# Graph network, second attention layer: gather, softmax and sums in one stage instead of three

**Trace summary.** The page is one execution under the profiler, slowest core; times in us unless marked ns, Lnnn a source line. Parts: engine busy times, 40 slices in busy tenths (PEclk is TensorE's granted clock), DMA queues, the critical chain, the costliest instruction groups (busy, mean ns, idle before and its releaser), DMA issues. The chain is left out here.

```text
span 2216.3 us, 29180 instructions
## 1 busy us (share of the span) xinstructions
PE 1332.0 (60%) x5777; PEld 904.3 (41%) x5777; DVE 1346.6 (61%) x2743; ACT 939.8 (42%) x2027; POOL 1305.9 (59%) x1279
## 2 busy tenths in 40 slices
PE   3999999999999617777730000177775444444442
PEld 2565566666656404455520000055453333333332
DVE  2799999989999675555520000389996544444443
ACT  1888888888888503333310000045553111111110
POOL 3677777777777204666657777100002777777776
PEclk8999999999999855555555555578876555555555
DMA  2455555565555521111101111022332222222221
GB/s 76 127 176 175 173 178 181 177 174 172 178 172 176 184 72 27 40 42 42 42 22 28 27 26 28 20 67 78 78 77 65 43 46 50 49 48 51 50 49 33
DMA packets 220028, 194.89 MB, mean 88 GB/s; under 512 B 134417, under 2 KB 145549, under 8 KB 219882
## 3 DMA queue, kind: packets, MB, share of 16 engines
q1 hardware_dynamic: 182362, 157.65, 23.7%
q0 software_dynamic: 37632, 36.89, 8.4%
HBM read 92.16 MB, written 111.09 MB: 92 GB/s over the span
## 5 line engine op out<-in xcount | busy, mean ns | idle before, releaser
L1586 POOL DMA_INDIRECT gx_a<-x_table,isrc_a x196 | 188.5, 962 | 357.8 <-DMA isrc_a<-srcx 298.4
L1141 POOL DMA_INDIRECT y_table<-xw,lasti x196 | 202.0, 1031 | 184.4 <-ACT xw L1172 131.7
L1228 PE MATMUL bank<-wts,msg_a 128*64 128x128 f32 x588 | 144.4, 397 | 269.2 <-DVE msg_a L1713 249.5
L627 POOL DMA_INDIRECT xe<-xs,isrc x196 | 205.2, 1047 | 122.9 <-issue 48.0
L1240 DVE TENSOR_TENSOR_SCAN run_a<-keep_a,run_a,bank 64x512 f32<-64x512 f32 x144 | 182.9, 1270 | 122.2 <-PE bank L1228 96.7
L627 POOL DMA_INDIRECT xe<-xt,idst x196 | 200.3, 1022 | 65.5 <-issue 65.5
L1596 POOL DMA_INDIRECT out<-orow_a,ilast_a x196 | 201.4, 1027 | 60.6 <-issue 56.5
L1318 POOL DMA_INDIRECT xw<-y_table,srci x196 | 185.5, 947 | 72.1 <-issue 62.4
L661 PE MATMUL bank<-a,wts 128*128 128x512 f32 x392 | 209.4, 616 | 22.5 <-ACT b L749 18.8
L1228 PEld LDWEIGHTS bank<-wts,msg_a 128*64 128x64 f32 x588 | 84.8, 159 | 322.5 <-issue 279.2
L829 DVE SCALAR_TENSOR_TENSOR b<-bank,col,b 128x512 f32<-128x512 f32 x196 | 145.9, 744 | 37.3 <-ACT b L755 36.1
(11 more groups left out here) (205 smaller groups left out, 3379.0 us busy)
## 6 DMA issues: line engine op xcount, KB each, us to landing
y_table<-yrow SPq DMA_DIRECT2D x98, 268.0 KB, 2.5
xT<-x SPq DMA_DIRECT2D x49, 512.0 KB
out<-orow SPq DMA_DIRECT2D x98, 256.0 KB
x_table<-x1row SPq DMA_DIRECT2D x98, 256.0 KB, 5.4
keep_a<-same_d SPq DMA_DIRECT2D x147, 128.0 KB
xd_d<-xe SPq DMA_DIRECT2D x98, 64.0 KB
ea_s<-ea SPq DMA_DIRECT2D x1, 6272.0 KB, 21.6
xd_a<-xd_d SPq DMA_DIRECT2D x49, 128.0 KB, 2.1
```

The costliest lines, as they stand in the source:

```text
L627: pool.indirect_dma_start(xe[s.odd][:, t, n * ROW:(n + 1) * ROW], None, rows, bass.IndirectOffsetOnAxis(ap=i[s.odd][:, t:t + 1], axis=0)). ...
L1141: pool.indirect_dma_start(v.y_table, bass.IndirectOffsetOnAxis(ap=v.lasti[:, t:t + 1], axis=0), v.xw[:, t, ROW2:2 * ROW2], None, bounds_ch ...
L1228: z = nc.tensor.transpose(bank[s.odd][0:C, t * P:(t + 1) * P], msg[s.odd][:, t, :], v.ident)
L1586: pool.indirect_dma_start(gx[s.odd][:, t, :], None, v.x1_table, bass.IndirectOffsetOnAxis(ap=isrc[s.odd][:, t:t + 1], axis=0)).then_inc(s_ ...
```

**Old kernel.**

- measured, median of three: 2217.51 us
- profiled execution, its own time: 2217.94 us
- its span: 2216.3 us
- busy in the span: PE 60%, DVE 61%, ACT 42%, POOL 59%

**Reference program.**

```python
def _gat_conv(x, src, dst, W, a_src, a_dst, b, heads, out_c, concat):
    xw = (x @ W).reshape(n, heads, out_c)
    asrc = jnp.einsum('nhc,hc->nh', xw, a_src)
    adst = jnp.einsum('nhc,hc->nh', xw, a_dst)
    s, d = concat([src, loop]), concat([dst, loop])
    e = jax.nn.leaky_relu(asrc[s] + adst[d], NEG_SLOPE)
    m = jax.ops.segment_max(e, d, num_segments=n)
    ex = jnp.exp(e - m[d])
    att = ex / (jax.ops.segment_sum(ex, d)[d] + SM_EPS)
    return segment_sum(xw[s] * att[:, :, None], d) + b
def _L0_gnn_ref(h, ...):
    x = _gat_conv(h, src, dst, W1, a1_src, a1_dst, b1, HEADS, 16, True)
    x = jax.nn.elu(_layer_norm(x, ln1_g, ln1_b))
    z = _gat_conv(x, src, dst, W2, a2_src, a2_dst, b2, 1, OUT_DIM, False)
    return jax.nn.elu(_layer_norm(z, ln2_g, ln2_b))
def _L1_gnn_ref(weight, review_feat, attn, cj, ci, ...):
    pa, ra = sigmoid(review_feat @ prob_w.T), sigmoid(review_feat @ review_score_w.T)
    m = (weight[src_idx] * pa + review_feat @ review_w.T * (ra * attn[:, None])) * cj[src_idx]
    return jax.ops.segment_sum(m, dst_idx, num_segments=ci.shape[0]) * ci
x = _layernorm(x + _L0_gnn_ref(x, ...))
return _layernorm(x + _L1_gnn_ref(x, ...))
```

**Patch.** gather2, the second softmax and aggregate2 become one function, second_layer. GpSimd issues all 196 gathers in order with one semaphore for each of eleven groups (5, 5, 5, 5, 5, 5, 5, 5, 4, 3, 2 steps). The softmax of a group is computed with one tile of 128 edges per partition: the running maximum restarts at each target and replaces the full maximum, the denominators are carried from group to group, and the message sum uses factors ("keep") that rescale the running sum when the maximum grows. These factors go through DRAM and come back broadcast. Messages of step k are formed at loop position k + 7 (LAG), its last operations at k + 14. The masks are stored as rows in DRAM during the dense stage.

In both sum stages the upper half of each running sum is moved to partitions 64 to 127 by a transfer, so that one matmul (layer one) or none (layer two, whose features are stored already centred through the sel2 weights) does the centring. Both loops are unrolled in full with three or four buffers, and every engine's operations stand in a new order with more steps between them. In layer two the line of the ELU moves from VectorE to ScalarE, the residual is added in PSUM by the centring matmul, and the result is written once into x1r, from which it is stored. The dense stage stores the targets' rows already transposed.

```diff
+GROUPS = (5, 5, 5, 5, 5, 5, 5, 5, 4, 3, 2)
+assert sum(GROUPS) == STEPS
+GROUP_END = [sum(GROUPS[:_g + 1]) for _g in range(len(GROUPS))]
+ROWS = 4 * max(GROUPS)
+LAG = 7
+FRESH, PREFRESH, LAST, MORE, ADD, LOOP = range(1, 7)
...
-        softmax(nc, sb, sem, bank, v, 1)
+        softmax(nc, sb, sem, bank, v)
         end_phase()
         aggregate1(nc, sb, sem, bank, w, vec, v)
         end_phase()
-        v.adc = sb("adc", [RQ, 2, 256])
-        gather2(nc, sb, sem, bank, w, vec, v)
-        end_phase()
-        softmax(nc, sb, sem, bank, v, 2)
-        end_phase()
         v.x1r = v.xw[:, :, 0:C]
-        aggregate2(nc, sb, sem, bank, w, vec, v)
+        second_layer(nc, sb, sem, bank, w, vec, v)
...
+                        after_apart(sp, s_eT, s.k + 1, v.s_passed)
+                        sp.dma_start(v.xd_d[bass.ds(s.k, 1)].rearrange("k h f n -> f (k h) n"),
+                                     xeT[C:P, :].rearrange("f (h n) -> f h n", h=2)).then_inc(s_xd, 16)
...
+                def lower_half(k):
+                    if 0 <= k < STEPS:
+                        sp.wait_ge(s_run, k + 1)
+                        sp.dma_start(run[k % 3][C:P, 0:256], run[k % 3][0:C, 256:512]).then_inc(s_low[k % 3], 16)
+                for m in range(ends):
+                    load_keep(m)
+                    lower_half(m - 2)
...
+                def centre(k):
+                    if 0 <= k < STEPS:
+                        pe.wait_ge(s_low[k % 3], 16 * (k // 3 + 1))
+                        after(pe, s_u, k - 1)
+                        nc.tensor.matmul(bank[2 + k % 2][:, 0:256], w("cbd"), run[k % 3][:, 0:256], start=True, stop=True
+                                         ).then_inc(s_h, 1)
...
+                for m in range(ends):
+                    variances(m - 4)
+                    centre(m - 3)
+                    turn_messages(m - 1)
+                    features(m - 5)
...
+                for m in range(ends):
+                    elu_exponent(m - 5)
+                    log_variance(m - 4)
+                    squares(m - 3)
+                    deviation(m - 4)
+                    features(m - 5)
...
+                for m in range(ends):
+                    segment_scan(m - 2)
+                    message_sum(nc, dve, step(m - 1), both, msg, s_both, s_fp, s_msg)
+                    elu_rows(m - 5)
+                    messages(m)
+                    norm_apply(m - 4)
+                    elu_line(m - 4)
...
+def second_layer(nc, sb0, sem, bank, w, vec, v):
+                for i in range(len(GROUPS)):
+                    t0, t1, n = span(i)
+                    for t in range(t0, t1):
+                        pool.indirect_dma_start(v.xw[:, t, 0:ROW2], None, v.y_table,
+                                                bass.IndirectOffsetOnAxis(ap=v.srci[:, t:t + 1], axis=0)).then_inc(s_ga[i], 16)
...
+                def load_rows(i):
+                    t0, t1, n = span(i)
+                    if i:
+                        sp.wait_ge(s_w, i)
+                        sp.wait_ge(s_wt, i)
+                        sp.wait_ge(s_kst, 16 * i)
+                    sp.dma_start(gr[0:n, 3:10, :], v.rows_d[:, t0 * P:t1 * P].rearrange("r (t j) -> t r j", j=P)
+                                 ).then_inc(s_gr, 16)
+                def store_keep(i):
+                    t0, t1, n = span(i)
+                    sp.wait_ge(s_w, i + 1)
+                    sp.dma_start(v.keep_d[t0 * P:t1 * P].rearrange("(t j) -> t j", j=P), gr[0:n, KIN, :]).then_inc(s_kst, 16)
...
+                def load_keep(k):
+                    if 0 <= k < STEPS:
+                        i = min(i for i in range(len(GROUPS)) if k < GROUP_END[i])
+                        sp.wait_ge(s_kst, 16 * (i + 1))
+                        after(sp, s_run, k - 2)
+                        sp.dma_start(keep[k % 3][:, :], v.keep_d[512 * k:512 * k + 512].unsqueeze(0).to_broadcast([C, 512])
+                                     ).then_inc(s_keep[k % 3], 16)
+                def lower_half(k):
+                    if 0 <= k < STEPS:
+                        sp.wait_ge(s_run, k + 1)
+                        sp.dma_start(run[k % 4][C:P, 0:256], run[k % 4][0:C, 256:512]).then_inc(s_low[k % 4], 16)
+                def load_x(k):
+                    if 0 <= k < STEPS:
+                        after(sp, s_cp, k - 1)
+                        sp.dma_start(xd[k % 2][:, :], v.xd_d[k].rearrange("h f n -> (h f) n")).then_inc(s_xd[k % 2], 16)
+                def store_rows(k):
+                    if 0 <= k < STEPS:
+                        sp.wait_ge(s_x1, k + 1)
+                        sp.dma_start(v.x1_table[NP:NP + EP].rearrange("(t p) f -> p t f", p=P)[:, 4 * k:4 * k + 4],
+                                     v.x1r[:, 4 * k:4 * k + 4, :]).then_inc(s_st, 16)
...
+                for m in range(ends):
+                    load_keep(m - LAG)
+                    lower_half(m - LAG - 2)
+                    load_x(m - LAG - 3)
+                    store_rows(m - LAG - 7)
+                    i = starting(m - 1)
+                    if i is not None:
+                        store_keep(i)
+                        if i + 1 < len(GROUPS):
+                            load_rows(i + 1)
...
+                def logits(i):
+                    t0, t1, n = span(i)
+                    pe.wait_ge(s_ga[i], 64 * GROUPS[i])
+                    pe.wait_ge(s_gr, 16 * (i + 1))
+                    after(pe, s_att, i)
+                    nc.tensor.matmul(chain[0:n, 0:P], v.xw[:, t0:t1, C], v.ident, start=True, stop=False)
+                    nc.tensor.matmul(chain[0:n, 0:P], v.ident[0:n, 0:n], gr[0:n, 3 + ADD, :], start=False, stop=True
+                                     ).then_inc(s_e, 1)
...
+                def residual_rows(k):
+                    if 0 <= k < STEPS:
+                        pe.wait_ge(s_xd[k % 2], 16 * (k // 2 + 1))
+                        after(pe, s_x1, k - 1)
+                        pe.wait_ge(s_y, k + 1)
+                        to = bank[5 + k % 2]
+                        for c in range(2):
+                            cut = slice(c * P, (c + 1) * P)
+                            nc.tensor.matmul(to[:, cut], xd[k % 2][:, cut], w("cbd"), start=True, stop=False)
+                            t = nc.tensor.matmul(to[:, cut], zT[k % 2][:, cut], w("cbd"), start=False, stop=True)
+                        t.then_inc(s_cp, 1)
...
+                for m in range(ends):
+                    now, before = starting(m), starting(m - 1)
+                    if now is not None:
+                        logits(now)
+                    turn_messages(m - LAG - 2)
+                    if now is not None:
+                        turn_tops(now)
+                    if before is not None:
+                        turn_sums(before)
+                    residual_rows(m - LAG - 5)
+                    if now is not None:
+                        carried_tops(now)
+                    if before is not None:
+                        carried_sums(before)
+                    variances(m - LAG - 3)
+                    if before is not None:
+                        turn_weights(before)
...
+                for m in range(ends):
+                    now, before = starting(m), starting(m - 1)
+                    elu_exponent(m - LAG - 5)
+                    line(m - LAG - 5)
+                    final_squares(m - LAG - 6)
+                    deviation(m - LAG - 4)
+                    squares(m - LAG - 3)
+                    final_log(nc, act, step(m - LAG - 6), ssum, logs, vec(EPS), s_red, s_sf, s_lf)
+                    final_exp(nc, act, step(m - LAG - 6), logs, scale, s_lf, s_x1, s_sf)
+                    if now is not None:
+                        weights_exp(now)
+                    if before is not None:
+                        weights_copy(before)
...
+                def largest(i):
+                    t0, t1, n = span(i)
+                    e, x = gr[0:n, SC, :], top[0:n, :]
+                    dve.wait_ge(s_e, i + 1)
+                    then(nc.vector.tensor_scalar(part[0:n, :], chain[0:n, 0:P], SLOPE, None, ALU.mult))
+                    then(nc.vector.tensor_tensor(e, part[0:n, :], chain[0:n, 0:P], ALU.max))
+                    then(nc.vector.tensor_tensor(part[0:n, :], e, gr[0:n, 3 + LOOP, :], ALU.max))
+                    nc.vector.tensor_tensor_scan(x, gr[0:n, 3 + FRESH, :], part[0:n, :], -BIG, ALU.add, ALU.max).then_inc(s_top, 1)
+                def largest_carry(i):
+                    t0, t1, n = span(i)
+                    dve.wait_ge(s_topt, i + 1)
+                    nc.vector.tensor_tensor_scan(topc[:, t0 + 1:t1 + 1], outer[:, t0:t1], chain[0:1, 128:128 + n],
+                                                 topc[:, t0:t0 + 1], ALU.add, ALU.max).then_inc(s_topc, 1)
+                def differences(i):
+                    t0, t1, n = span(i)
+                    dve.wait_ge(s_topb, i + 1)
```

(194 more changed lines are left out.)

408 lines of the change are left out of this document (199 added, 209 removed).

**Effect.** The kernel now needs 10.2% less time.

The changed kernel takes 1990.65 us (median of four runs, 1989.94 to 1992.89) instead of 2217.85 us (median of four runs: the three of before and one more). The ratio is 0.8979, with a 95% interval of 0.8964 to 0.8995. The forecast was 1950 us, with a range from 1910 to 1995 us.

What follows compares the result with a forecast made beforehand. The prediction took the gathers to bound the merged second layer and the scatters aggregate1; gains of 225 us and some 40 us came to 265 us, so 1952 us, put at 1950 us, between 1910 and 1995 us.

Steps and rivals of the forecast that it cites:

- the overlap in the second layer: Second layer: gathers, softmax and message sums run at the same time, 316 us instead of 541, a gain of 225 us.
- VectorE's work: Merged second layer: 3.5 us a step plus 1.3 us for small softmax operations, 4.8 us, close behind the gathers' 5.07 us.
- the gathers should set the pace: Merged second layer: four gathers a step, 5.07 us, limit the stage, with VectorE close behind at 4.8 us and some stalls.
- stalls and set-up: Merged second layer: some 15 us added to the gathers and the drain within the 316 us.
- the drain: End of the merged second layer: 13 loop positions, some 50 us of the 316 us.
- The gathers' own pace: Second layer: 196 gathers at 1.28 us make 251 us; before the change, one started every 1.27 us.
- Aggregate1, the first layer's sum: First layer: new order and more buffers reach the scatters' pace, 5.2 us a step instead of 6.09, some 40 us less.
- The last stage: Aggregate3, after the second layer: expected to be untouched by the change.
- The forecast's strongest way to a slower kernel: Merged second layer: softmax hand-offs stall each loop position, 57 positions at 10.3 us, 590 us, kernel 2227 us; chance of slower 0.02.

**Why the prediction was right but 40 us low.**

- **Main cause: the overlap in the second layer.** The forecast was that the gathers and the sums of the second layer, once in a row, would run at the same time and win 225 us. They won 199 us, from 541.3 to 342.2 us, and the time came out 4 us inside the upper end of the range. When all gathers had to end before the first softmax group, with nothing else changed, the kernel took 2191.25 us instead of 1990.65 us: 200.6 of the 227 us are the overlap. The second layer then took 546.7 us, no less than the three old stages, so the new loop as it stands brought nothing by itself. That run kept the stalls told of below; without the overlap and without the stalls no kernel was run.
- **VectorE's work was sized right.** The forecast gave it 3.5 us a step and 1.3 us a step for the small softmax operations, 4.8 us together. Most steps without softmax take 3.6 to 3.8 us. The 19 small operations of a group of five add up to 6.6 us by their mean durations, 1.3 us a step. They come once a group, however few steps it has, which the forecast left out.
- **Its stalls were mis-sized, and the pace with them.** The step that failed is "the gathers should set the pace" with 15 us for stalls and set-up. In the 260 us from 1180 to 1440 us VectorE lost 33 us before one operation, the ELU's last step, because ScalarE, which works in program order, stood at the softmax exponent or weights copy of a group with two ready ELU operations behind it: two waits of 1.75 us in each group. A group of five took 28.2 us, 5.64 us a step, while its twenty gathers took 26.5 us. The small groups fell further behind: four and three steps took 24.5 and 21.3 us, their gathers 21 and 16 us. The last logits came at 1405.8 us, 28 us after the last gather had started at 1377.3 us. From there the drain took 55 us, where the forecast had 50. With ScalarE's two ELU operations moved ahead of the softmax operations the kernel took 1969.74 us, a group of five 26.4 us, and the last logits came 16 us after the last gather's start, so that the gathers set the pace of the groups of five, as forecast. From the last gather's start to its end the stage then needed 68 us instead of 84, where the forecast had 65.
- **The gathers' own pace was 1.33 us apart, not 1.28.** They start from 1118.9 to 1377.3 us, 258 us where the forecast had 251. The forecast took the pace that they had with nothing beside them and added a hundredth. With the sums held back until the gathers were done, they were 1.25 us apart (1.27 before the change). The gathers of layer two lasted 1020 ns in the mean in the changed kernel, mostly beside VectorE, and 946 ns alone. The Trainium skill, page "SBUF — State Buffer", section "SBUF: two separate sides", says that a two-port operation of VectorE locks GpSimd out of the ports through which it writes the descriptors of its transfers, so that such a transfer waits. The trace agrees in the means alone: the five longest gathers, 1.93 to 1.94 us each, all ran beside the same row of operations (the message product, the norm's scaling, a reduction, a short scan and the sum of two messages), and no run shows that any of these is a two-port operation. No run took single VectorE operations away, so what held the gathers up stays open.
- **Aggregate1, the first layer's sum, won 32 us by its stage, not 40.** The forecast had the scatters as its limit, and that was right: its messages now run at 3.27 us a step, from 824.8 to 981.8 us, but the scatters go on until 1108 us. Their size was wrong. The forecast used the median duration, 0.972 us, and so 1.29 us from one to the next; the profile before already had their mean, 1.031 us. Measured after is a mean of 1.054 us, 1.373 us apart. From the first to the last scatter's start it took 268 us, 26.5 us less than before but 16 us more than the 252 us at the forecast's pace. The stage also won 5.6 us that the forecast did not have, as the first scatter came 15.7 us after the first message instead of 21.3 us; by this luck the miss is only 8 us. With the old first-layer sum put back alone the kernel took 2017.88 us, 27 us more.
- **The last stage was not quite untouched.** The forecast left it alone; it took 527.2 us instead of 523.7 us. GpSimd issues back to back in this stage, and its 196 gathers there were busy for 192.3 us instead of 188.5 us, which is the size of the miss. Without the overlap, and with the old first-layer sum, they took 188.4 and 188.5 us and the stage 522 us in both; with ScalarE's operations moved they took 192.8 us and the stage 527 us, one profiled execution each. Why they lengthen stays open.
- **The sum of the misses.** 26 us in the second layer (7 in the gathers, 14 from there to the last logits, 5 in the drain), 8 us in aggregate1 and 3.5 us in the last stage make 37 to 38 us of the 40.65 us. Another 2 us is that the sum gave 1952 us and was put at 1950 us. The forecast's strongest way to a slower kernel, loop positions of 10.3 us throughout, was far off: from one ELU's last step to the next they took at most 9 us but for two of 10.7 and 11.5 us, and 5.5 us on average over the stage. Its mechanism is there all the same: a hand-off in the softmax costs two positions of each group 1.75 us.

**What to carry to other kernels.**

Where one engine only issues transfers and the others wait for the last of them, look for a running form of the reduction that can start on a part of the data. Here the overlap that it allows was worth 200 us, although the form itself, with its stalls, was no cheaper than the old one. In a merged pipeline, look for an engine that stands at a late input with ready work behind it in its program order; putting the ready work first cost nothing and gave 21 us. For an engine that issues back to back, take the mean from first to last start of a stretch with the same neighbours, not the median of one instruction: the median of the scatters was 0.972 us in both kernels, their mean 1.031 and 1.054 us.

**What the runs showed of the hardware that was not expected.**

GpSimd's indirect transfers lengthen beside VectorE. The scatters of aggregate1 in the changed kernel, while the other engines work (824 to 997 us) and once they are done (997 to 1117 us); count, busy us and mean ns:

```profile
L1155 POOL DMA_INDIRECT y_table<-xw,lasti x110 | 123.0, 1118 | 118.2 <-ACT xw L1230 85.0 <-issue 33.2
```

```profile
L1155 POOL DMA_INDIRECT y_table<-xw,lasti x86 | 83.6, 972 | 28.9 <-issue 28.9
```

Three of the first part, and VectorE's ELU line beside them:

```profile
941.92 1.36 POOL L1155 DMA_INDIRECT y_table<-xw,lasti  x1 [0.30 <-issue]
...
942.87 0.54 DVE L1275 TENSOR_SCALAR g_a<-b_a,wts,col 128x256 f32<-128x256 f32 x1
...
943.59 1.00 POOL L1155 DMA_INDIRECT y_table<-xw,lasti  x1 [0.30 <-issue]
...
944.89 1.18 POOL L1155 DMA_INDIRECT y_table<-xw,lasti  x1 [0.30 <-issue]
```

The pattern recurs every 10 us with three VectorE steps of 3.3 us. The longest are those that have the message product (mean 1.42 us) or the ELU line (1.35 us) beside them 0.95 us after their start, and that line itself takes 0.54 instead of 0.41 to 0.44 us there. The kernel before shows the same: scatters that had the message product, a TENSOR_TENSOR, there lasted 1.17 us in the mean (42 of them), those with the running sum or the ELU's last step 0.97 us (80). The coincidence is shown; that the one holds up the other was not tried.

The granted clock of TensorE rose in aggregate1 with nearly the same arithmetic (654 matmuls recorded before, 588 after, as the centring takes one instead of two). Before, in 293 us, the mean was 0.55 of the full 2.4 GHz, so mostly the lower level of 1.2 GHz; after, in 173 us, it was 0.96, nearly all at the upper level (the two windows of the trace; columns: busy us of PE, PEld, DVE, ACT, POOL, clock, DMA share, GB/s). TensorE was busy for 75% of the first and 65% of the second. In the changed kernel the clock was 0.50 from 824 to 834 us, with TensorE busy for 5.15 of these 10 us, and 0.98 in the next 10 us, with 7.05 us busy. With the old first-layer sum put back it was 0.56 again.

```profile
824.00:1117.00 293.00, 220.50 (x654) 143.75 (x654) 162.53 (x284) 104.58 (x234) 183.82 (x178) 0.55 0.14 39
```

```profile
824.00:997.00 173.00, 112.10 (x588) 70.62 (x588) 162.28 (x294) 100.21 (x246) 123.01 (x110) 0.96 0.28 72
```

TensorE's busy time halved. The scatters ended the stage, over 110 us after the last matmul, at 996 us, so a shorter TensorE time did not end it sooner.
